# An SSM convolution kernel: loads from a DRAM scratch moved into the next step

### What does this kernel compute?

```python
dt = jnp.exp(log_dt)
A = -jnp.exp(log_A_real) + 1j * A_imag
dtA = A * dt[:, None]
P = dtA[:, :, None] * jnp.arange(length, dtype=jnp.float32)
Cs = Cc * (jnp.exp(dtA) - 1.0) / A
K = 2.0 * jnp.einsum('hn,hnl->hl', Cs, jnp.exp(P)).real
...
u_m = u * mask[:, None, :]
y = jnp.fft.irfft(u_f * k_f, n=n)[..., :Lq]
y = y + u_m * D[:, None]
return y * mask[:, None, :]
```

### Which lines change?

The loads from the scratch are taken out of `move_blocks`. The store of window k + 2 stays at its place in SP's step k; the wait for its landing and the four loads stand at the head of SP's step k + 1. The wait for `u_split` at the head of a step asks for one half less (the first half of window k), and its condition reaches one channel further at the end. ACT's rounding of window k + 1 moves from quarters 1 and 2 to quarters 2 and 3, and its wait for `blocks_in` with it; POOL's subtraction follows by its semaphore. DVE's two turns move from quarters 0 and 1 to quarters 1 and 2, with their waits for x and for `blocks_in`.

```diff
-            def move_blocks(w, i):
+            def store_blocks(w, i):
                 eng.wait_ge(blocks_turned, w * 2)
...
+            def load_blocks(w, i):
+
                 eng.wait_ge(blocks_out, w * 16)
                 for a in range(4):
                     eng.dma_start(W[i][QUAD * a:QUAD * (a + 1), :, :, :].rearrange("p i m b -> p i (m b)"),
-                                  scratch[:, a, :].rearrange("(i p) n -> p i n", i=4)).then_inc(blocks_in[i], 16)
+                                  blocks[i, :, a, :].rearrange("(i p) n -> p i n", i=4)).then_inc(blocks_in[i], 16)
...
             def step(k, u, q):
-                if exists(k, 2) and not first(k):
-                    eng.wait_ge(u_split, k * 2 + 2)
+                if exists(k, 1) and not first(k):
+                    eng.wait_ge(u_split, k * 2 + 1)
+                    load_blocks(k + 1, (u + 1) % 2)
                 if exists(k, 2):
                     load_toeplitz(k + 2, (u + 2) % UNROLL)
...
                 if exists(k, 2):
-                    move_blocks(k + 2, u % 2)
+                    store_blocks(k + 2, u % 2)
...
-                    if exists(k, 1) and not first(k) and d in (1, 2):
-                        if d == 1:
+                    if exists(k, 1) and not first(k) and d >= 2:
+                        if d == 2:
                             eng.wait_ge(blocks_in[(u + 1) % 2], gathers(quad_of(k, q), u, 1) * 64)
-                        u_hi(u + 1, d - 1)
+                        u_hi(u + 1, d - 2)
...
-                        if d < 2:
-                            if d == 0:
+                        if d in (1, 2):
+                            if d == 1:
                                 eng.wait_ge(x_loaded[(u + 2) % UNROLL], (landings(quad_of(k, q), u, 2) + 1) * 16)
                                 if not first(k):
                                     eng.wait_ge(blocks_in[u % 2], gathers(quad_of(k, q), u, 0) * 64)
-                            turn_blocks((u + 2) % UNROLL, d)
+                            turn_blocks((u + 2) % UNROLL, d - 1)
```

More of the change, by code:

```diff
@@ L371, in T_of @@
                 return TPK[:, r, i, 0:CH]
-            def move_blocks(w, i):
+            def store_blocks(w, i):
                 eng.wait_ge(blocks_turned, w * 2)
-                scratch = blocks[i, :, :, :]
-                eng.dma_start(scratch.rearrange("p a n -> p (a n)"), V[i][:, :, :, :].rearrange("p a m b -> p (a m b)")).then_inc(blocks_out, 16)
+                eng.dma_start(blocks[i, :, :, :].rearrange("p a n -> p (a n)"),
+                              V[i][:, :, :, :].rearrange("p a m b -> p (a m b)")).then_inc(blocks_out, 16)
+            def load_blocks(w, i):
                 eng.wait_ge(blocks_out, w * 16)
```

### Where does the old version spend its time?

The page is one execution under the profiler, slowest core; times in us unless marked ns, Lnnn a source line. Parts: engine busy times, 40 slices in busy tenths (PEclk is TensorE's granted clock), DMA queues, the critical chain, the costliest instruction groups (busy, mean ns, idle before and its releaser), DMA issues.

```text
span 2010.6 us, 43336 instructions
## 1 busy us (share of the span) xinstructions
PE 1708.5 (85%) x11148; PEld 1604.6 (80%) x11148; DVE 1351.7 (67%) x3545; ACT 956.5 (48%) x2961; POOL 1088.8 (54%) x1788
## 2 busy tenths in 40 slices
PE   4888888888888888888888888888888888888888
PEld 3878787887878888788888888788888888878887
DVE  8666666666666676666766666667667666767664
ACT  3444444544444445444544454454444444444543
POOL 4455554555545655555565566555555655655551
PEclk9999999999999999999999999999999999999999
DMA  3667667677667767666777767677776767766775
GB/s 119 206 213 220 223 212 215 224 220 223 215 220 220 232 219 227 214 222 219 235 222 226 227 225 233 210 233 220 227 227 221 224 220 235 222 221 219 230 228 181
DMA packets 172911, 439.79 MB, mean 219 GB/s; under 512 B 21089, under 2 KB 123746, under 8 KB 140386
## 3 DMA queue, kind: packets, MB, share of 16 engines
q1 hardware_dynamic: 172898, 439.63, 68.8%
HBM read 234.49 MB, written 205.06 MB: 219 GB/s over the span
## 4 chain that ended last, share of the span: by engine, by line
DMA 75%; SPq 18%; issue 4%; PE 2%; DVE 1%; ACT 0%; DVEq 0%; POOL 0%; ACTq 0%; POOLq 0%
DMA blocks<-v 46%; DMA out<-x 28%; SPq L380 10%; SPq L357 4%; SPq L398 3%; PE ps_y L862 1%; SPq L413 0%; DMA x<-in_x 0%; SPq L375 0%; SPq L356 0%; SPq L409 0%; DMA w<-blocks 0%; PE ps_state L939 0%; DVE u1lo L747 0%; DVE dve_prod L307 0%
## 5 line engine op out<-in xcount | busy, mean ns | idle before, releaser
L862 PE MATMUL ps_y<-readout_decay,state 128*128 128x384 f32 (+1 forms) x2688 | 667.0, 356 | 135.1 <-DVE state L811 121.8
L862 PEld LDWEIGHTS ps_y<-readout_decay,state 128*128 128x128 f32 x2688 | 421.3, 190 | 199.0 <-DVE state L811 195.9
L811 DVE TENSOR_TENSOR state<-ps_state,state 128x128 fp32r<-128x128 f32 x896 | 255.2, 285 | 382.2 <-ACT state L575 374.3
L862 PE MATMUL ps_y<-toeplitz_proj_k,u1hi 128*128 128x256 f32 (+2 forms) x2048 | 464.9, 310 | 2.0 <-issue 2.0
L862 PE MATMUL ps_y<-toeplitz_proj_k,u0hi 128*128 128x256 f32 (+2 forms) x2048 | 462.4, 309 | 0.0
L817 DVE COPY_PREDICATED x<-mask,ps_y 128x256 f32<-128x256 uint8 x1024 | 448.6, 438 | 0.4 <-issue 0.4
L491 POOL TENSOR_TENSOR u0lo<-w,u0hi 128x512 fp32r<-128x512 f32 x126 | 176.6, 1402 | 488.4 <-ACT u0hi L549 488.4
L569 ACT ACTIVATE state_t<-ps_y 128x128 f32<-128x128 f32 x896 | 246.2, 275 | 401.1 <-PE ps_y L862 401.1
L575 ACT ACTIVATE state<-ps_state 128x128 fp32r<-128x128 f32 x896 | 243.3, 272 | 301.1 <-PE ps_state L939 300.9
L939 PE MATMUL ps_state<-ident,state_t 128*128 128x128 f32 x896 | 255.8, 286 | 137.3 <-ACT state_t L569 134.0
L862 PEld LDWEIGHTS ps_y<-toeplitz_proj_k,u1hi 128*128 128x128 f32 x2048 | 358.5, 189 | 2.4 <-issue 2.4
(11 more groups left out here) (139 smaller groups left out, 1945.9 us busy)
## 6 DMA issues: line engine op xcount, KB each, us to landing
x<-in_x SPq DMA_DIRECT2D x127, 1024.0 KB, 6.7
out<-x SPq DMA_DIRECT2D x127, 1024.0 KB, 4.4
blocks<-v SPq DMA_DIRECT2D x127, 512.0 KB, 7.4
w<-blocks SPq DMA_DIRECT2D x508, 128.0 KB, 2.6
toeplitz_proj_k<-k_pad SPq DMA_DIRECT2D x256, 128.0 KB, 3.8
k_pad<-toeplitz_proj_k SPq DMA_DIRECT2D x128, 32.0 KB, 2.3
x<-in_x SPq DMA_DIRECT2D x2, 512.0 KB, 4.8
out<-x SPq DMA_DIRECT2D x1, 512.0 KB, 3.8
```

Of the source, the lines that this page charges most:

```text
L811: eng.tensor_tensor(S[:, pn % 4, 1, :], ps_state[pn % 2][:, 0:P], S[:, pn % 4, 0, :].bitcast(F32), ALU.subtract).then_inc(s_split, 1)
L862: ins = eng.matmul(dst, lhs[i == 2], rhs[i == 1], start=first and i == 0, stop=i == 2, skip_group_check=True)
```

### What were the times without the change?

| | before |
|---|---|
| median of the runs | 2011.08 us (3 runs, 2008.61 to 2013.75) |
| the profiled execution | 2012.31 us |
| its span | 2010.6 us |
| PE busy | 1708.5 us (85%) |
| DVE busy | 1351.7 us (67%) |
| ACT busy | 956.5 us (48%) |
| POOL busy | 1088.8 us (54%) |
| DMA engines | 68.8% of 16 engines' span, 219 GB/s |
| TensorE clock granted | 1.00 |

### Faster or slower?

Run time went down by 10.6%.

The changed kernel takes 1796.03 us (median of 8 runs, 1791.6 to 1802.7) against 2009.49 us before (8 runs): ratio 0.8937, 95% interval 0.892 to 0.8954. The forecast was 1783, range 1721 to 1910. The profiled execution took 1791.5 us, its span 1789.8.

A forecast was written before the change was run, and what follows sets the result against it. SP's loop, standing 7.07 us a step for the scratch store, was taken as the bound. 13.61 + 0.25 - 0.62 + 0.36 = 13.6 us a step instead of 15.44, over 124 steps, gave 1783 us, range 1721 to 1910.

The forecast's parts named there:

- (a): SP no longer waits for the store just issued: 7.07 us a step leave its loop, which falls to 8.4 us.
- The length of a step: Unhindered first step 13.61 us, plus 0.25 turn, minus 0.62 decay scalars, plus 0.36 tables: 13.6 us instead of 15.44.
- (b): Scratch loads land about 6.8 us into a step, ACT's rounding due at 7.0; wait 0 to 0.6 us, cost counted 0.
- (c): DVE's second turn, moved to quarter 2, delays L811 by 0.6 us and costs 0.25 us a step (bounds 0 to 0.70).
- (d): ACT's roundings and POOL's subtractions and matrices move one quarter back; POOL has the room, so cost 0.
- Rival 3: POOL's subtraction blocks DVE for a whole instruction at the q rounding: 14.6 us a step, 1907 us; chance 0.04.
- (e): Table work on DVE: the moved turn meets table pieces and pushes decay scalars, +0.36 us a step; decay scalars averaged, -0.62.
- The bounds: Lower: free turn, hidden tables, 13.1 us a step, 1721 us. Upper: turn, loads and tables dear, 14.6 us, 1907 us.
- Rivals 1 and 2: Two-step ring of scratch store and loads bounds: 1938 us, chance 0.20 (whole or part); with longest landings 2105 us, chance 0.08.
- Rival 4: Nothing is gained, as the state chain is as long as a step anyway: 2011 us; chance 0.04.

The follow-up runs named there:

- e1: The changed kernel with SP's wait for the store to the scratch put back right behind that store: 1982.29 us, ratio 0.9817.
- e2b: The kernel before with only the quarters of DVE's turns and ACT's roundings changed, SP as before: 2011.81 us, ratio 0.9981.
- e8: The changed kernel with DVE's turns in quarters 0 and 1, blocks stored ahead of the x load, scratch loads ahead of the same step's output store: 1795.55 us.
- e4: The changed kernel with DVE's turns back in quarters 0 and 1: 1805.89 us, ratio 0.8937.
- e3: The changed kernel with DVE's turns and ACT's roundings back in their old quarters, SP as changed: 2311.51 us, ratio 1.1462.
- e6: The changed kernel with an extra 512 KB load into a spare buffer ahead of the four scratch loads: 2539.76 us, ratio 1.2598.

### Why was the prediction right or wrong, point by point?

**(a) SP's loop: right.** Its wait at the loads fell by some 860 us, DVE's wait for x went, and SP follows the engines. Put back alone, the wait brings 2% off the kernel before in place of 11% (e1); and the loop, not the place of the waits on the engines, is what bounded (e2b).

**The length of a step: right as a total, partly by luck.** 13.6 us were forecast, 13.64 measured. What the traces show for the sum's terms is 13.61 - 0.62 (the step that it started from had the decay scalars, as the forecast says), + 0.33 for the loads where it had 0, + 0 for the turn where it had 0.25, + 0.20 for longer decay scalars and about 0.11 for the clock where it had 0.36 for tables: 13.63.

**(b) The loads' due time was right, their landing was not.** The rounding was due 7.0 us into the step; in the step shown (start at 1005.32) it was ready to go at 12.44, 7.1, and started at 13.26, 7.9. The median step has the last load landed at 8.0, where 6.8 was taken and 7.6 was the upper bound: the loads were first issued at 1.27 instead of 0.8, and the four issues took 2.65 in place of 1.74. ACT waited 0.8 us a step, past the 0.6 that the forecast had named as the sign of being wrong here. The slack behind the rounding that it counted on is there, but it is 0.56 us and does not cover the wait: the 0.33 us that the mean step loses are this term's, set down as 0. The Trainium skill (DMA: Bandwidth & Descriptors, Queues, rings and completion order) says that an engine consumes the descriptors of one ring in their order; with the output's megabyte ahead the loads land after 4.4 us and without it after 2.8 (e8), so the trace agrees.

**(c) The turn in quarter 2: wrong.** 0.25 us were forecast; no cost shows, neither when the turn is taken away (e4) nor in the steps of the changed kernel in which the loads were in time. The step "L811 would start 0.6 us later" held DVE's queue to be the last to end; ACT's chain ended later. By chance the size was near that of (b)'s missing term, so the sum came out right with one cause in place of another.

**(d) The roundings and POOL: wrong.** POOL did have the room that the forecast gave it, and ACT didn't wait for its matrices. What the forecast missed is whom POOL's subtraction then lies beside: DVE's decay scalars went from 2.5 to 3.1 us (the six medians summed), and the spacing over them from 3.32 to 3.92 in the median; the first step, from which the forecast took it, had 3.09. Rival 3 had the mechanism, and a whole instruction of POOL as its size, but at the q rounding, where it would have come in every step; the price at the decay scalars is 31 x 0.60 = 19 us. The argument that gave rival 3 only 0.04 misread: L751 is held by POOL's subtraction too, and stretched by only 0.25 us because that subtraction is mostly over when L751 comes.

**(e) The tables: the size near, the cause another.** +0.36 us a step were set down for table work that the turn would push. Measured are 0.81 / 4 = 0.20 for the decay scalars held by POOL (a mean spacing of 3.90 against the 3.09), and what follows them at the lower clock: the changed kernel's mean of 0.992 is 29 us at 1.2 GHz, some 14 us of loss, 0.11 a step. By this estimate the time would have been near 1782 without the clock.

**The bounds.** The lower one does not come out of its own terms: with the turn free and the tables hidden 13.61 - 0.62 is 12.99 us a step and not 13.1, some 1707 us and not 1721. The measured time lies well above either.

**Rivals 1 and 2** were not what bounds, but the loads are on the chain with 12%, and the place that they named is where the changed kernel loses most in an ordinary step. **Rival 4** is out. What made 2105 us a rival, loads later than ACT's work, does exist: e3 is that kernel, at 1.15.

### What carries over to other kernels?

Where one queue issues everything in order, a wait for a transfer just issued costs the whole loop, not the transfer: put the dependent issue a step later, and move its user by as much as the landing moves, or (e3) it is slower than before. When work moves between engines' time slots, ask not only whether the engine has room there, but which instruction of its neighbour it will then lie beside. And a total that comes out right doesn't show that its terms were: here two of them changed places.

### What did the runs show of the hardware that was not expected?

- A 64 x 4 `tensor_scalar` of DVE took 1.16 us in place of 0.17 while POOL subtracted 128 x 512 numbers, and ended with it. A 64 x 256 subtraction of DVE that came with 0.39 us of POOL's left ended 0.28 us behind it (0.67 in all instead of 0.42); a 128 x 257 one that started first kept its 0.41, and POOL's took 1.51 instead of 1.29.
- The granted TensorE clock fell to half for a short stretch (0.50 from 998.8 to 1002.0 in e8) after a gap of 1.85 us in otherwise dense work. A gap alone doesn't do it: in the kernel before PE waited up to 3.2 us and the clock stayed at 1.00, and of some 30 gaps of about 1.8 us over the decay scalars 23 were followed by the lower clock in e8 and 6 in the changed kernel. What decides between them is not shown.
- Issuing four DMAs of 128 KB took 1.74 us behind a store that had landed and 2.86 behind the output's megabyte; with the loads ahead of the output (e8) it was 1.86 in the median.
- A 512 KB read of x, always the same rows 4 KB long, landed 8.4 us after its issue behind the output's megabyte (e6), about as late as a whole 1 MB x load further behind (9.1), and put the loads off by 4.3 us. Why it takes so long is open.
